# Second cross attention of a decoder stack: the mask products contract 128 rows instead of 1

**Profile.** The page is one execution under the profiler, slowest core; times in us unless marked ns, Lnnn a source line. Parts: engine busy times, 40 slices in busy tenths (PEclk is TensorE's granted clock), DMA queues, the critical chain, the costliest instruction groups (busy, mean ns, idle before and its releaser), DMA issues.

```text
span 227.0 us, 3423 instructions; the slowest of 8 cores (224.6 to 227.0 us)
## 1 busy us (share of the span) xinstructions
PE 200.5 (88%) x1250; PEld 153.2 (67%) x1250; DVE 159.2 (70%) x259; ACT 132.0 (58%) x312; POOL 112.0 (49%) x102
## 2 busy tenths in 40 slices
PE   7299946898889999999988999999988899999884
PEld 5174623888777887888787767687765677466551
DVE  3239699999699999999997756662795523762511
ACT  2056859859999969999980122123883113662341
POOL 1400007999999999999999115121000107340120
PEclk9769996799999999999999988999999969999999
DMA  6991598942003004000000000000000000000001
GB/s 144 300 352 78 35 301 270 334 180 44 0 0 95 1 0 130 13 0 3 0 0 3 1 0 0 0 3 0 0 0 3 0 0 0 4 0 0 1 3 46
DMA packets 2227, 13.31 MB, mean 59 GB/s; under 512 B 266, under 2 KB 674, under 8 KB 1826
## 3 DMA queue, kind: packets, MB, share of 16 engines
q1 hardware_dynamic: 2210, 13.09, 20.0%
HBM read 12.80 MB, written 0.29 MB: 58 GB/s over the span
## 4 chain that ended last, share of the span: by engine, by line
PE 46%; DVE 14%; POOL 14%; ACT 12%; issue 8%; DMA 4%; SPq 0%; DVEq 0%; POOLq 0%
POOL ro_region L413 9%; PE ps L921 4%; DMA inproj_sb<-inproj_dram 4%; POOL inject L401 4%; DVE xc_region L1338 4%; PE ps L940 3%; PE ps L1143 3%; DVE state L1405 3%; PE ps L1265 3%; ACT soft_region L626 3%; PE ps L1209 3%; PE ps L1121 2%; PE ps L776 2%; PE ps L1111 2%; PE ps L801 2%
## 5 line engine op out<-in xcount | busy, mean ns | idle before, releaser
L413 POOL TENSOR_TENSOR ro_region<-state,b_region 128x1024 f32<-128x1024 f32 x20 | 47.3, 2378 | 0.2 <-DVE state L1405 0.2
L921 PE MATMUL ps<-head_sb,inject 128*128 128x128 f32 x256 | 35.9, 285 | 6.8 <-ACT inject L553 2.7
L921 PEld LDWEIGHTS ps<-head_sb,inject 128*128 128x128 f32 x256 | 29.6, 146 | 12.9 <-ACT inject L553 4.7
L1405 DVE TENSOR_TENSOR_SCAN state<-soft_region,ps 128x1024 f32<-128x1024 f32 x16 | 36.0, 2272 | 0.8 <-ACT soft_region L626 0.8
L626 ACT ACTIVATE soft_region<-delta_region,a_neg 128x255 f32<-128x255 f32 x84 | 35.3, 505 | 2.2 <-DVE soft_region L1344 2.2
L940 PE MATMUL ps<-head_sb,ro_region 128*128 128x128 f32 x256 | 33.3, 274 | 1.0 <-POOL ro_region L413 1.0
L450 POOL TENSOR_TENSOR rstd_sb<-var_sb,half_c 128x1 f32<-128x1 f32 x10 | 5.5, 552 | 53.4 <-DVE var_sb L1506 53.4
L940 PEld LDWEIGHTS ps<-head_sb,ro_region 128*128 128x128 f32 x256 | 28.5, 141 | 3.5 <-issue 2.3
L401 POOL TENSOR_SCALAR inject<-inproj_sb,bt 128x512 f32<-128x512 f32 x34 | 23.2, 701 | 0.0
L626 ACT ACTIVATE b_region<-delta_region,a_neg 128x255 f32<-128x255 f32 x44 | 18.8, 506 | 0.0
L553 ACT ACTIVATE inject<-inproj_sb,bt 128x512 f32<-128x512 f32 x28 | 18.7, 719 | 0.0
(11 more groups left out here) (252 smaller groups left out, 389.2 us busy)
## 6 DMA issues: line engine op xcount, KB each, us to landing
layers_sb<-layers_dram SPq DMA_DIRECT2D x1, 4072.0 KB, 23.2
context_sb<-context_dram SPq DMA_DIRECT2D x1, 2517.0 KB, 18.1
b_region<-c_scratch SPq DMA_DIRECT2D x2, 768.0 KB, 8.7
inproj_sb<-inproj_dram SPq DMA_DIRECT2D x1, 1024.0 KB, 9.1
b_region<-c_scratch SPq DMA_DIRECT2D x2, 512.0 KB, 5.9
proj_sb<-proj_dram SPq DMA_DIRECT2D x1, 896.0 KB, 12.3
b_region<-c_scratch SPq DMA_DIRECT2D x2, 256.0 KB, 4.9
rows<-rows_dram SPq DMA_DIRECT2D x1, 512.0 KB, 23.7
```

The lines of the kernel that those rows point to most:

```text
L413: pool.tensor_tensor(chunks(readout[:, step % RO, :]), chunks(state[step % HBUF]), c_rows[:, n:n + 1, :].broadcast_to([P, CH, SEQ]), ALU.m ...
L921: last = pe.transpose(INJECT[step % 2][:, c * SEQ + t * P:c * SEQ + (t + 1) * P], inject[:, step % INJ, t * DIN + c * P:t * DIN + (c + 1) ...
L1405: dve.tensor_tensor_scan(state[step % HBUF][:, lo:hi][:, way], decay[step % DBUF][:, lo:hi][:, way], INJECT[step % 2][:, lo:hi][:, way], 0 ...
```

**Old kernel.**

| what | value |
|---|---|
| median of 3 runs | 227.92 us (227.13 to 243.53) |
| profiled execution | 228.79 us; span of its slowest core, core 0, 227.0 us |
| spans of cores 0 to 7 | 227.0, 225.8, 225.4, 225.2, 224.9, 224.6, 226.3, 226.5 us |
| mean granted TensorE clock | core 0: 0.955; the others 0.960 to 0.962 |
| busy, core 0 | PE 200.5 us (88%), DVE 159.2 us (70%), ACT 132.0 us (58%), POOL 112.0 us (49%) |
| L1202, the mask products, core 0 | 8 of 1 x 512 bf16, 374 ns median of one; 3.3% of the chain of work that ended last from 140 to 202 us |

**Reference program.**

```python
xn, ln = layernorm(ctx), layernorm(x)          # ctx: 256 keys, x: 256 queries
q = ln @ Wq.T
kv = concatenate([xn @ Wkv.T, ln @ Wlkv.T])    # 512 keys: 256 of the context, 256 of x
k, v = kv[..., :256], kv[..., 256:]            # 4 heads of 64
attn = rmsnorm(q) * scale @ rmsnorm(k).T
attn = where(mask of the first 256 keys, attn, -max)   # keys of x are never masked
out = softmax(attn) @ v @ Wo.T + bo
```

**Modification.** The whole region of 128 partitions and 256 float32 columns (512 in bfloat16) is set to zero by VectorE, and its row 0 is then filled with the mask; before, only row 0 was written, in two halves. Each mask product now has all 128 rows of the ones and of this tile as operands. Their number, columns and places in the program stay, and so does what they add to each bank.

```diff
-        mask_row = mask[0:1, :].bitcast(BF16)
+        mask_rows_bf = mask[:, :].bitcast(BF16)
...
                 for c in range(T):
                     for h in heads:
-                        pe.matmul(HEAD_BANKS[h][:, c * BANK:(c + 1) * BANK], spin[0:1, 1::2], mask_row, start=True, stop=False, skip_group_check=True)
+                        pe.matmul(HEAD_BANKS[h][:, c * BANK:(c + 1) * BANK], spin[:, 1::2], mask_rows_bf, start=True, stop=False, skip_group_check=True)
...
             dve.wait_ge(s["mask_in"], 16)
-            dve.tensor_scalar(mask_row[:, 0:SEQ], mask_u8[:, :], 1.0, -MASKED, ALU.subtract, ALU.mult).then_inc(s["head_consts"], 1)
-            dve.memset(mask_row[:, SEQ:2 * SEQ], 0.0).then_inc(s["head_consts"], 1)
+            dve.memset(mask[:, :], 0.0).then_inc(s["head_consts"], 1)
+            dve.wait_ge(s["head_consts"], 1)
+            dve.tensor_scalar(mask_rows_bf[0:1, 0:SEQ], mask_u8[:, :], 1.0, -MASKED, ALU.subtract, ALU.mult).then_inc(s["head_consts"], 1)
```

**Outcome.** The kernel now needs 0.78% less time.

| what | before | after |
|---|---|---|
| median | 227.92 us (3: 227.13, 227.92, 228.37) | 226.2 us (4: 226.10, 226.14, 226.31, 226.41) |
| ratio after / before | | 0.9922, 95% interval 0.9903 to 0.9942: about 1.8 us less |
| profiled execution | 228.79 us | 226.14 us |
| span of its slowest core | 227.0 us (core 0) | 224.3 us (core 7) |

In some executions of several kernels here, before and after among them, two or more cores of a die run at a lower clock throughout (240 to 249 us, whatever the kernel), so these executions stand in no time and no ratio given from here on, and such cores in no comparison of cores.

A forecast was written before the change was run, and what follows sets the result against it. TensorE was taken as the limit around the change. The 1.6 us saved on L1222, lowered to 1.3 us for clocks lost elsewhere, with VectorE's clearing costing nothing to 0.2 us, gave 226.6 us, range 225.4 to 228.1.

The forecast's parts named there:

- The main cause, the clock: Behind the one-row mask products core 0's clock falls to 0.50; 128 rows should mostly hold it, saving 1.6 us on L1222.
- the products should cost what they did, since only columns count: Mask products on TensorE: four of 512 columns take 1.03 us with one row, and more rows should add nothing.
- Cores 2 and 4 gain nothing: The two cores without the clock fall save nothing, ending at 225.4 and 224.9 us, so the slowest core comes to about 225.4.
- The 0.3 us taken off for a clock lost elsewhere: A core may lose its clock somewhere else instead, so the gain was lowered from 1.6 to 1.3 us.
- a sign for its mechanism: Core 0's other late place with clock 0.50, from 136 us, also lies behind one-row products, L1025; no size given.
- The VectorE delay: VectorE clears 128 rows before its first addition, perhaps 0.2 us more; hidden behind TensorE work, costing nothing to 0.2 us.
- The fall comes from the idle time ahead of the mask: TensorE's idle 1.4 us or so, not the single row, causes the fall; nothing saved, 228.1 us; no separate chance given.

**Why the prediction was right about the clock and wrong about one term.**

The change made the kernel about 1.8 us faster (ratio 0.9922), and the main cause is that TensorE's granted clock no longer falls to 0.50 behind the four mask products ahead of the projections: a fall cost 1.68 us on each of the six cores that had one. Another 0.40 us went on every core, at the full clock, from pauses where the number of rows changes.

**The main cause, the clock: right.** The step was that one-row products pass for little work, so that TensorE's granted clock falls to 0.50 (1.2 GHz) behind them, and that 128 rows would hold it. After the change no core falls behind the mask products; before, six of eight did, and the stretch from the out-projection of the first attention to the kernel's last product line took 47.3 us on those against 45.6 on the others: 1.68 us (47.30 - 45.62). With the four early mask products alone back at one row, and everything else of the change kept, six of eight cores fell again and the time was that of before (ratio 0.9987, interval 0.9962 to 1.0011). With only the four late ones back at one row none fell and the gain stayed (0.9927, interval 0.9907 to 0.9946). The Trainium skill, "TensorE: Matmul & The Clock Gate", Part 1, says that the clock depends on how busy TensorE has lately been. This case's rows agree only if busy means more than the busy time of a profile: PE was recorded busy through the one-row products (1.00 us of each microsecond), and the clock fell to 0.50 all the same.

**The step that failed: "the products should cost what they did, since only columns count".** This term was put at nothing, and it was 0.40 us on every core. Inside a run of products the step holds: four took 1.03 us with one row, 32, 64 or 128. It left out the places where the number of rows changes, and there the time went, at the full clock: 0.30 us around the early four, between 128-row products (0.09 us ahead of them, 0.20 behind them up to the second projection), and 0.10 us at the late ones. The late ones gained only where they follow a 128-row `keep_warm`; between 64-row scores nothing moved. With 64 rows the early four lost the same 0.30 us as with one, so it is not the single row that costs; that it is the change of the number fits all these places. The Trainium skill, "TensorEngine Tiling (Array Packing)", Key Properties, says that a change of tiling mode drains TensorE. The places of the pauses agree with that; that each pause is such a drain no run here shows, and of the 0.20 us behind the early four, half stands on one product of the first projection (483 ns instead of 379).

**"Cores 2 and 4 gain nothing": wrong by this term.** A core whose clock had held also saves 0.40 us, so one that fell saves 2.08 us (47.30 - 45.22), not 1.6.

**The sum: too short by the missing term.** 1.3 us were forecast, 226.6 us; the ratio of 0.9922 is 1.8 us of 227.9. The 1.6 us of the clock was sized well (1.68), the 0.40 us was missing, and 0.3 us was taken off for clocks lost elsewhere instead. With the missing term the forecast's own working gives 2.0 us: core 2, which would then be the last, ends at 225.0 us (225.4 - 0.40), against 227.0, and 1.7 us with the 0.3 taken off. Why the measured 1.8 us is less than 2.0 was not taken apart; the cores start into this stretch up to 2.7 us apart (173.20 to 175.86 us before, 172.61 to 175.24 us after), so the slowest core of an execution need not be one that saved the full 2.08 us.

**The 0.3 us taken off for a clock lost elsewhere: not shown.** In the profiled executions one core of eight lost its clock at about 134 us, behind the four one-row products of L1025, in both kernels: core 0 before (42.56 us from L1025 to the out-projection, against 41.73 to 41.74 on the others) and core 7 after (42.62 against 41.73 to 41.74). So this fall, of 0.8 to 0.9 us, did not come in place of the one that the change removed. The forecast also took it as a sign for its mechanism. That is weak: every kernel here has these products at one row, none of the experiments changed them, and most cores (48 of 60) kept their clock there. No idle time stands right ahead of them.

**The VectorE delay: right in kind.** It was put at 0.2 us and at a cost of nothing to 0.2 us; the first addition stands 0.31 us later, the second 0.16 us, and TensorE's next lines stand where they stood.

**"The fall comes from the idle time ahead of the mask", the way to the other side: refuted as sole cause.** The idle time was given as 1.4 us; it is 0.92 us, the rest being the transposes. It is still there after the change and the clock holds on all cores. With the early four laid twice, all six cores compared fell with one row and none of six with 128. That one-row products need such an idle time ahead of them to let the clock fall is neither shown nor excluded.

**What to carry to other kernels.**

A product of one row, as for a mask or a bias, cost TensorE as much time here as one of 128 rows (1.03 us for four). Where such products stand among full ones, try a zero-padded operand of 128 rows: here it saved the pauses where the number of rows changes (0.40 us) and kept the granted clock up (1.68 us on a core that had lost it). Look at the clock of all cores, not only the slowest one's: a fall on six of eight cores, with two that escaped, gave its price before any experiment. To size an effect of half a microsecond in a kernel whose whole time scatters by one, measure a stretch between two products of one engine, here repeatable to 0.07 us between cores of one kind.

**What the runs showed of the hardware.**

- At equal busy time, the number of rows in use told how often the clock fell: falls on 12 of 16 cores with four early products of one row, 3 of 8 with 32 rows, 0 of 8 with 64, 0 of 16 with 128. Between one row and 32 the counts are too small to tell a difference. The late one-row products, two at a time between denser work, brought none about on the 22 cores that had them.
- The zeros in the other 127 rows of the moving operand did not matter: rows that add nothing to the sum held the clock.
- A fall, once there, lasted 3.4 us on each of the 12 cores with four early one-row products, and cost 1.64 to 1.71 us; with eight, one core of six stayed at 0.50 for 6.8 us and needed 1.6 us more than the others.
- Around four products of one, 32 or 64 rows among 128-row ones TensorE lost 0.30 us at the full clock; changing one row to 128 between 64-row products gained nothing.
- Whether a core falls behind the same products depends on something that differs between cores and runs: in the kernel before two of eight escaped.
